# Sixteen batches of a two-stage residual block on one core: TensorE's loop in pairs of batches, and another order for the second batch's turn

**Trace summary.** How to read it: one execution, slowest core, us unless ns; L and a number is a source line. 1 busy time by engine, 2 the same in 40 slices (tenths; PEclk the granted TensorE clock), 3 DMA queues, 4 the chain that set the end, 5 groups by cost and what they waited for, 6 DMA issues and landing times.

```text
span 668.9 us, 14213 instructions
## 1 busy us (share of the span) xinstructions
PE 643.7 (96%) x5099; PEld 621.7 (93%) x5099; DVE 532.7 (80%) x927; ACT 296.9 (44%) x678; POOL 319.2 (48%) x267
## 2 busy tenths in 40 slices
PE   8989888999999998999999998999999999999997
PEld 6678887999999998999999998999999999999997
DVE  6898977888788787878878886887988788587464
ACT  6755335354353533535353542435345353533222
POOL 5595465454454544444444544345554444434322
PEclk9998989999999999999999999999999999999999
DMA  8443014233232322424231232413224232212100
GB/s 320 149 137 119 2 47 112 63 83 93 72 119 72 93 57 61 102 72 119 66 93 49 83 91 74 116 41 93 68 75 107 56 103 56 50 36 70 46 21 21
DMA packets 49406, 55.29 MB, mean 83 GB/s; under 512 B 5648, under 2 KB 30480, under 8 KB 49344
## 3 DMA queue, kind: packets, MB, share of 16 engines
q1 hardware_dynamic: 49344, 54.40, 28.8%
HBM read 39.60 MB, written 14.78 MB: 81 GB/s over the span
## 4 chain that ended last, share of the span: by engine, by line
PE 79%; DVE 12%; issue 4%; ACT 2%; DMA 2%; POOL 1%; SPq 0%; DVEq 0%; ACTq 0%; POOLq 0%
PE bank L1406 15%; PE bank L1407 15%; PE bank L1408 15%; PE bank L1431 7%; PE bank L1432 7%; PE bank L1433 7%; PE bank L1511 3%; PE bank L1509 3%; PE bank L1510 3%; DVE act L987 2%; DVE act L991 1%; DMA stage<-h_blocks_dram 1%; DVE den L1142 1%; DVE hx L1034 1%; DVE ww_lo L1126 1%
## 5 line engine op out<-in xcount | busy, mean ns | idle before, releaser
L527 POOL TENSOR_TENSOR a_lo<-act,a_hi 128x512 fp32r<-128x512 f32 x127 | 177.1, 1395 | 238.3 <-ACT a_hi L693 238.2
L693 ACT ACTIVATE a_hi<-act 128x512 fp32r<-128x512 f32 x127 | 80.1, 631 | 214.1 <-DVE act L991 214.0
L1406 PE MATMUL bank<-yT_hi,w_hi 128*128 128x256 f32 x512 | 144.3, 282 | 5.5 <-issue 5.5
L1407 PE MATMUL bank<-h2T_lo,w_hi 128*128 128x256 f32 x512 | 143.8, 281 | 0.0
L1406 PE MATMUL bank<-h2T_hi,w_hi 128*128 128x256 f32 x512 | 143.6, 280 | 0.2 <-DVE act L991 0.2
L1407 PE MATMUL bank<-yT_lo,w_hi 128*128 128x256 f32 x512 | 143.7, 281 | 0.0
L1408 PE MATMUL bank<-yT_hi,w_lo 128*128 128x256 f32 x512 | 143.6, 280 | 0.0
L1408 PE MATMUL bank<-h2T_hi,w_lo 128*128 128x256 f32 x512 | 143.5, 280 | 0.0
L1431 PE MATMUL bank<-w_hi,a_hi 128*128 128x256 f32 x496 | 139.5, 281 | 1.7 <-POOL a_lo L527 1.1
L1432 PE MATMUL bank<-w_lo,a_hi 128*128 128x256 f32 x496 | 139.6, 281 | 0.0
L1433 PE MATMUL bank<-w_hi,a_lo 128*128 128x256 f32 x496 | 139.4, 281 | 0.0
(11 more groups left out here) (140 smaller groups left out, 1080.0 us busy)
## 6 DMA issues: line engine op xcount, KB each, us to landing
rows<-mod_rows SPq DMA_DIRECT2D x30, 256.0 KB, 3.8
stage<-weights SPq DMA_DIRECT2D x27, 256.0 KB, 4.7
h_blocks_dram<-stage SPq DMA_DIRECT2D x108, 64.0 KB, 1.8
stage<-h_blocks_dram SPq DMA_DIRECT2D x27, 256.0 KB, 3.1
hx<-x SPq DMA_DIRECT2D x16, 256.0 KB, 4.0
x_again<-x SPq DMA_DIRECT2D x16, 256.0 KB, 3.9
out<-x SPq DMA_DIRECT2D x15, 256.0 KB, 2.5
y_blocks_dram<-stage SPq DMA_DIRECT2D x52, 64.0 KB, 1.8
```

The source lines that it names most:

```text
L527: pool.tensor_tensor(a_lo[:, s, :], act[:, s % NACT, :], a_hi[:, s, :].bitcast(F32), ALU.subtract).then_inc(alo_ready, 1)
L693: se.activation(a_hi[:, s, :], act[:, s % NACT, :], ACT.Copy).then_inc(ahi_ready, 1)
L1406: pe.matmul(out, w_hi[:, c:c + P], hi, start=k == 0, stop=False)
L1407: pe.matmul(out, w_hi[:, c:c + P], lo, start=False, stop=False)
```

**Timings so far.**

- time, median of 3: 672.24 us
- the profiled execution: time, span: 670.72 us, 668.9 us
- PE (matmuls): 643.7 us busy, 96%, 5099 matmuls
- PEld (weight loads): 621.7 us, 93%, 5099
- DVE (VectorE): 532.7 us, 80%
- ACT (ScalarE): 296.9 us, 44%
- POOL (GpSimd): 319.2 us, 48%
- instruction fetch queue q8: 47 packets, 0.77 MB
- instruction fetch queue q14: 15 packets, 0.12 MB

**Task.**

```python
# x: 16 batches x 256 positions x 256 features, all float32
mod = (_silu(L0_c) @ L0_wmod).reshape(16, 6, 1, -1)      # six rows of modulation per batch
sa, ca, ga, sb, cb, gb = (mod[:, i] for i in range(6))
ga, gb = (sign(g) * maximum(abs(g), 0.25) for g in (ga, gb))
h = _layernorm(x) * (1 + ca) + sa
x = x + ga * attn(h)                                      # the mixer
h = _layernorm(x) * (1 + cb) + sb
x = x + gb * ffn(h)                                       # 256 -> 1024 gate and up, silu, 1024 -> 256

def attn(x):
    q, k, v = split(_rms(x) @ w_qkv.T)
    q, k = _rms(q), _rms(k)
    w = exp(k)
    y = sigmoid(q) * (cumsum(w * v, axis=1) / (cumsum(w, axis=1) + 1e-06))
    u, g = split(y @ w_swiglu.T)
    return x + u * silu(g) @ w_out.T
```

**Modification.** Four things change, and the arithmetic stays as it was. TensorE's hardware loop makes 6 rounds of two batches in place of 3 rounds of four; the other engines keep their loops of four. The turn of batch 1 (with `Q`, `T`, `Y` of batch 2 and the first `G` of batch 0) has another order on all compute engines. The fourth batch's h is transposed on TensorE (`A(at(3))`) and no longer goes through DRAM, so the trips through DRAM start one batch later. GpSimd's splits of the chunks 13 to 26 and its small powers stand elsewhere, with waits on VectorE's and SyncE's progress ahead of some.

```diff
@@ -65,6 +65,11 @@
 def at(b, i=0):
 
     return 4 * i + b, 2 * i + b // 2, b % 2, i + b // 4, b % 4
+
+
+def pair_at(b, i):
+
+    return 2 * i + b, i + b // 2, b % 2, 0, 0
 
 
 def later(b):
@@ -388,11 +393,11 @@
 
             def put_h(b):
 
-                sp.wait_ge(h_blocks, b - 2)
+                sp.wait_ge(h_blocks, b - 3)
                 put(h_blk, h_dram, h_put)
 
             def get_h(b):
-                sp.wait_ge(h_put, 16 * QUADS * (b - 2))
+                sp.wait_ge(h_put, 16 * QUADS * (b - 3))
                 get(h_feat, h_dram, h_got)
 
             def put_h2(b):
@@ -492,14 +497,13 @@
             load_x(at(4))
             sp.wait_ge(h2_done, TPB)
             load_rows2(1)
-            put_h(3)
+            sp.wait_ge(h_done, TPB * 4)
             load_rows1(4)
-            sp.wait_ge(whi_ready, NCH)
-            sp.wait_ge(wplo_ready, lo_count(NCH - 1, True))
-            get_h(3)
             sp.wait_ge(x1_ready, 2)
             mixer_rows(2)
             load_x(at(5))
+            sp.wait_ge(whi_ready, NCH)
+            sp.wait_ge(wplo_ready, lo_count(NCH - 1, True))
             with sp.Fori(LOOP[0], LOOP[1] - 1) as i:
                 for k in range(2, 6):
                     step(at(k, i))
@@ -628,33 +632,36 @@
             low(s_step(0, 0), 0)
             split(11)
             low(s_step(0, 1), 1)
-            split(12)
+            split(12, 13)
             low(s_step(0, 2), 2)
-            split(13, 14)
+            split(14)
             low(s_step(0, 3), 3)
-            split(15)
+            pool.wait_ge(h_done, TPB * 3)
             b = 1
-            split(16)
+            split(15, 16, 17)
+            low(s_step(b, 0), 0)
             rms_scale(at(2))
-            split(17)
-            low(s_step(b, 0), 0)
             ln2_scale(0)
-            split(18)
-            qk_scale(2)
-            split(19)
+            pool.wait_ge(h2_done, TPB)
             low(s_step(b, 1), 1)
             ln1_scale(3)
+            qk_scale(2)
+            pool.wait_ge(h_done, TPB * 4)
+            split(18)
+            pool.wait_ge(ww_sum, 3)
             low(s_step(b, 2), 2)
+            split(19)
+            pool.wait_ge(wwlo_ready, 3)
             split(20)
             low(s_step(b, 3), 3)
             split(21, 22)
             low(g_step(0, 0), 0)
             split(23)
+            pool.wait_ge(y_ready, 3)
             low(g_step(0, 1), 1)
             split(24, 25)
             low(g_step(0, 2), 2)
             split(26)
-            hT_lo_back(3)
             low(g_step(0, 3), 3)
             ln2_scale(1)
             with pool.Fori(*LOOP) as i:
@@ -812,7 +819,7 @@
 
             def hT_hi_back(b):
 
-                se.wait_ge(h_got, 16 * (b - 2))
+                se.wait_ge(h_got, 16 * (b - 3))
                 high_back(hT_hi, h_feat, hThi_ready)
 
             def h2T_hi_back(b):
@@ -900,52 +907,51 @@
             tanh_q_part(at(1))
             high(s_step(0, 1), 1)
             tanh_s(0, 2)
-            split(12, 13)
+            split(12, 13, 14)
             high(s_step(0, 2), 2)
-            split(14)
             tanh_s(0, 3)
             split(15)
             high(s_step(0, 3), 3)
             split(16)
             yT_hi_part(at(1))
-            hT_hi_part(at(2))
             h_squares(at(2))
             b = 1
             tanh_s(b, 0)
             split(17)
+            hT_hi_part(at(2))
             high(s_step(b, 0), 0)
+            tanh_s(b, 1)
             split(18)
-            qk_part(at(2), 0, 1)
-            v_out_part(at(2), 0, 1)
-            qk_part(at(2), 1, 0)
-            v_out_part(at(2), 1, 0)
-            tanh_s(b, 1)
+            qk_part(at(2), 0, 0)
+            v_out_part(at(2), 0, 0)
+            high(s_step(b, 1), 1)
+            split(19)
+            qk_part(at(2), 1, 1)
+            v_out_part(at(2), 1, 1)
+            tanh_s(b, 2)
+            exp_part(at(2))
+            high(s_step(b, 2), 2)
             h2T_hi_part(0)
-            split(19)
-            exp_part(at(2))
-            high(s_step(b, 1), 1)
             ww_hi_part(at(2))
-            tanh_s(b, 2)
+            tanh_s(b, 3)
             split(20)
-            high(s_step(b, 2), 2)
+            tanh_q_part(at(2))
+            high(s_step(b, 3), 3)
             split(21)
-            tanh_s(b, 3)
+            tanh_g(0, 0)
+            hT_hi_part(at(3))
             split(22)
-            high(s_step(b, 3), 3)
-            tanh_q_part(at(2))
+            high(g_step(0, 0), 0)
+            tanh_g(0, 1)
             split(23)
-            tanh_g(0, 0)
-            high(g_step(0, 0), 0)
+            high(g_step(0, 1), 1)
+            tanh_g(0, 2)
             split(24)
-            tanh_g(0, 1)
-            high(g_step(0, 1), 1)
+            yT_hi_part(at(2))
             split(25)
-            yT_hi_part(at(2))
-            tanh_g(0, 2)
+            high(g_step(0, 2), 2)
+            tanh_g(0, 3)
             split(26)
-            high(g_step(0, 2), 2)
-            hT_hi_back(3)
-            tanh_g(0, 3)
             high(g_step(0, 3), 3)
             with se.Fori(*LOOP) as i:
                 for k in range(2, 6):
@@ -1041,8 +1047,6 @@
 
             def h_to_blocks(B):
                 ve.wait_ge(h_done, TPB * (B[0] + 1))
-                if later(B[0] - 3):
-                    ve.wait_ge(h_put, 16 * QUADS * (B[0] - 3))
                 blocks(h_blk, hx[:, B[4], :, :], h_blocks)
 
             def h2_to_blocks(b):
@@ -1318,33 +1322,31 @@
             yT_lo_part(at(1))
             b = 1
             x1_part(at(0), acc_d)
+            gated_s(b, 0)
             hT_lo_part(at(2))
             rms_prep(at(2))
-            gated_s(b, 0)
             ln2_stats(at(0))
             ln2_scaled(at(0))
+            gated_s(b, 1)
             ln2_h(0)
+            ln1_stats(at(3))
             qk_args(at(2))
-            gated_s(b, 1)
-            h2T_lo_part(0)
+            ln1_h(at(3))
+            gated_s(b, 2)
             wv_part(at(2))
             ww_sum_part(at(2))
+            h2T_lo_part(0)
             ww_lo_part(at(2))
-            ln1_stats(at(3))
-            gated_s(b, 2)
-            ln1_h(at(3))
+            gated_s(b, 3)
             cum_part(at(2))
             rec_part(at(2), 0)
-            gated_s(b, 3)
+            gated_g(0, 0)
             rec_part(at(2), 1)
-            ve.wait_ge(whi_ready, NST * 2 + 1)
-            ve.wait_ge(wplo_ready, lo_count(NST * 2, True))
-            h_to_blocks(at(3))
-            gated_g(0, 0)
+            hT_lo_part(at(3))
             y_part(at(2))
             gated_g(0, 1)
+            x1_part(at(1), acc_o)
             yT_lo_part(at(2))
-            x1_part(at(1), acc_o)
             gated_g(0, 2)
             ln2_stats(at(1))
             ln2_scaled(at(1))
@@ -1641,30 +1643,31 @@
             O(0, 2)
             Y(at(1))
             O(0, 3)
-            A(at(2))
             b = 1
             S(b, 0, None)
-            Q(at(2), 0, 1, s_step(b, 0))
-            Q(at(2), 1, 0, s_step(b, 0) + 1)
-            S(b, 1, TPB * 2 + 1)
+            A(at(2))
+            S(b, 1, None)
+            Q(at(2), 0, 0, s_step(b, 0) + 1)
+            O(b, 0)
+            Q(at(2), 1, 1, s_step(b, 1) + 1)
+            S(b, 2, TPB * 2 + 1)
+            O(b, 1)
             N(0)
-            S(b, 2, TPB * 2 + 2)
-            O(b, 0)
+            S(b, 3, TPB * 2 + 2)
             T(at(2))
-            S(b, 3, None)
-            O(b, 1)
+            O(b, 2)
             G(0, 0)
-            O(b, 2)
+            A(at(3))
             G(0, 1)
             O(b, 3)
+            G(0, 2)
             Y(at(2))
-            G(0, 2)
             Dn(0, 0)
             G(0, 3)
             Dn(0, 1)
-            with pe.Fori(*LOOP) as i:
-                for k in range(2, 6):
-                    step(at(k, i))
+            with pe.Fori(2 * LOOP[0], 2 * LOOP[1]) as i:
+                for k in range(2, 4):
+                    step(pair_at(k, i))
             step(at(NBATCH - 2))
             b = NBATCH - 1
             S(b, 0, None)
```

**After the run.** Run time went down by 3.1%.

The kernel after takes 651.35 us (median of 4 runs, 650.98 to 651.58) where the kernel before takes 672.5 us: 0.9685 of the time, 95% interval 0.967 to 0.9701, or 21.2 us less.

The account below looks back on a forecast made before the run. The prediction took TensorE to bound the kernel, busy for 643.7 of 668.9 us. From 672.2 us it took 5.5 for the loop and 4.5 for the turn, giving 662 us, range 657.5 to 676.5.

Parts of the forecast that it names:

- The loop: At TensorE's jumps back: a round of two batches is still at hand, so two issue stalls, 5.5 us together, go.
- The turn: Turn of batch 1: three TensorE waits (3.0, 2.8, 2.7 us) and 1.3 us of half clock can go, 9.8 at most.
- only half of the 9.8 us: Turn of batch 1: VectorE is busy 9.43 of 10 us, so only 5 us of gain was expected.
- a term of 4.5: Turn of batch 1: net gain, 5 us expected less 0.5 us for the four added transposes.
- The fourth h on TensorE: Turn of batch 1: 3.0 us waiting for activations, late because ScalarE sat 5.6 us on a DRAM trip, can go.
- The rival, a stall at each jump back: TensorE's loop: every jump back stalls as before, 8.3 us more, ending at 676 us; three chances in ten.

**Why the prediction was wrong: the loop held, the turn was worth three times its term.**

The direction held: 662 us was said and 651.35 us measured, 21.2 us less than before. The main cause is the turn of the second batch, about 13 us of it, because TensorE lost nearly all its waits there, and the half clock behind them, and not half of them. The hardware loop in pairs gave the rest.

- **The loop, said to give 5.5 us.** Right, and perhaps low. With the loop in pairs alone the kernel took 664.6 us against 672.65 beside it, and its profiled span was 5.9 us shorter. The two stalls of a round of four batches (5.5 us) are gone, and none stands at the five jumps of a round of two. TensorE's fetch queue carried 15 packets for 47, which fits rounds that are not fetched again. "Runtime: NRT & Kernel Launch" of the Trainium skill, section on instruction fetch, gives TensorE room for 2048 instructions; the traces agree with that for rounds of about 1,260 and 2,510. The same section says that a taken branch whose target is outside a window of two pages forces a fetch; at these five jumps the trace shows no stall, so there the measurement decides against it.

- **The turn, said to hold at most 9.8 us.** This sum of waits was too small, because it looked only from 60 us on. At 50 us TensorE waited 1.8 us for the third batch's layer norm (batch 2) and then ran at a mean granted clock of 0.83 over 10 us: 3.4 us that were in the profile before, and the diff moves the splits beside exactly those passes.

- **VectorE busy 9.43 of 10 us in the turn, so only half of the 9.8 us was expected.** This is the step that failed: the 9.8 us were halved to 5 because of VectorE's busy share. In the kernel after, VectorE is busy 9.49 us of the 10 from 70 to 80 us, and TensorE does not stand idle in them. From 60 us on its waits fell from 8.5 to 0.6 us and the 1.7 us of lower clock went too; with the 3.4 us at 50 us that is 13 us for a term of 4.5. The share counts time in which VectorE's instruction was stretched by a GpSimd pass beside it, and it does not say which result TensorE needs first. Rows of the kernel before, VectorE, and the last one of the kernel after:

```profile
65.99 2.65 DVE L1116 TENSOR_TENSOR tok<-tok 128x256 f32<-128x256 f32 x2 [0.23 <-ACT tok L759]
74.23 1.92 DVE L1034 SCALAR_TENSOR_TENSOR hx<-hx,rstd,rows 128x256 f32<-128x256 f32 x2
```

```profile
65.40 0.76 DVE L1120 TENSOR_TENSOR tok<-tok 128x256 f32<-128x256 f32 x2
```

The two products of `tok` took 2.65 us, and 0.76 us in the new order. Four passes of the third batch's layer norm at 47 us took 4.8 us beside GpSimd's passes and 1.7 us when GpSimd waited for them. In the 10 us that the prediction looked at, the stretch was only about 1 us (1.92 us for two passes that take 0.87 us without a neighbour). "SBUF — State Buffer" of the Trainium skill, section "Who interferes with whom", says that a VectorE instruction with two inputs in SBUF contends with a GpSimd instruction that reads SBUF. The traces agree: such a pass took 1.46 us beside a pass of GpSimd, and one with an input in PSUM 0.68 us with or without.

- **What the splits' place was worth.** With the loop in pairs and the fourth h on TensorE, one hold on GpSimd, so that the later splits wait for the layer norm, took the time from 660.7 to 658.13 us. With GpSimd's whole order put back in the kernel after, it took 659.4 us, 8.0 us more. Its trace shows 4.1 us of that as the stretched layer norm (2.4 us of waiting, 1.7 us of lower clock) and 2.7 us as waits because GpSimd's old order no longer fits VectorE's new one. So the 8.0 us are not the price of the stretch alone.

- **The fourth h on TensorE, said to free the 3.0 us before Q of the fourth batch.** Right in kind and too small. Added to the loop in pairs it took the time from 664.6 to 660.7 us. Those two waits fell from 2.8 to 1.1 us, the wait for y from 2.7 to 0.8, and the half clock behind y went; a wait of 1.6 us came ahead of the added transposes, where only their own work, 0.5 us, had been counted.

- **TensorE's new order.** The prediction did not price its parts. With the cumulative sum and y's transposes put back one step earlier the kernel took 655.14 us, 3.8 us more: 2.3 us of waiting and a clock down to 0.50 behind it. With the third batch's h transposed earlier again it took 650.77 us, no more than before that edit: the place of this step gave nothing once the passes it waits for were short.

- **The rival, a stall at each jump back.** It did not come. It also set the upper side of the range at 676.5 us, while the lower side left only 4.5 us for a turn worth more than its term.

Step by step the runs give 8.0 us for the loop, 3.9 for the fourth h, 2.6 for a single hold of the splits, and 6.8 for all the rest together. What a part costs when it is put back in the full change is another number, since the orders of the engines fit each other. How the 6.8 us divide between TensorE's, VectorE's and ScalarE's order and the later holds was not separated; no run has VectorE's or ScalarE's new order alone. A round of three batches was not tried, so where between about 1,260 and 2,510 matmuls and loads the stall begins stays open.

**What to carry to other kernels.**

Busy time of VectorE is not all work, and a high share of it does not bound what TensorE can gain. Look for one instruction at two durations in the trace (here 0.44 and 1.46 us), see what GpSimd does beside the longer one, and try to place GpSimd's passes beside VectorE's PSUM passes, by a wait if need be. Before cutting a hardware loop into fewer, longer rounds, look at the stall at the jump back and at the packets of the fetch queue: here a short round with more jumps was cheaper than a long one with fewer. Price a wait of TensorE with the lower clock behind it, where the trace shows one. Putting one engine's order back in a kernel where all orders were changed measures the misfit as well: add the part to the old order too.

**What the runs showed of the hardware that was not expected.**

- Five jumps back in TensorE's loop over about 1,260 matmuls and loads showed no stall, and the queue carried 15 packets for the kernel; over about 2,510 each jump cost 2.3 to 3.1 us, and the queue carried 47.
- The granted clock did not fall after every wait. A wait of 1.5 us left it at 1.00 (at 46 to 48 us in the kernel after), and so did one of 2.4 us for ww_lo in the kernel before (at 68 to 71 us). Behind 1.8 us in the kernel before, 2.3 us with `T` put back and 2.4 us with GpSimd's order put back, it fell to 0.50, 0.50 and 0.55 in a stretch of 2 us. What the difference depends on stays open.
- The two sides do not pay alike. A split took 1.28 us beside passes over PSUM, 1.44 us beside the layer norm passes, and 1.75 us in the kernel after at 79 us, partly beside the longer pass that makes y; the layer norm pass took 1.46 us for 0.44.
